# Slot rows in a ring of four buffers, loaded as 32-column blocks and turned on VectorE

**Profiler page.** How to read it: one execution, slowest core, us unless ns; L and a number is a source line. 1 busy time by engine, 2 the same in 40 slices (tenths; PEclk the granted TensorE clock), 3 DMA queues, 4 the chain that set the end, 5 groups by cost and what they waited for, 6 DMA issues and landing times. The chain is left out here.

```text
span 360.4 us, 4231 instructions
## 1 busy us (share of the span) xinstructions
PE 297.7 (83%) x1336; PEld 218.1 (61%) x1336; DVE 186.5 (52%) x448; ACT 122.0 (34%) x224; POOL 75.5 (21%) x91
## 2 busy tenths in 40 slices
PE   0363969898989898959992999979699999999980
PEld 0242858776878687748861665445456566677660
DVE  5989889988999899695201021212111322122210
ACT  6043736664666466102020122111112112121210
POOL 5815000000000000047520022214132323311311
PEclk9995899999999999998998799989999999999997
DMA  8999910000000003994258012453633132331121
GB/s 242 440 335 412 429 73 0 0 31 0 0 0 29 1 0 113 382 385 173 96 169 350 1 31 44 98 184 60 230 44 44 31 44 35 56 44 31 15 29 15
DMA packets 14993, 42.30 MB, mean 117 GB/s; under 512 B 1664, under 2 KB 12160, under 8 KB 13184
## 3 DMA queue, kind: packets, MB, share of 16 engines
q1 hardware_dynamic: 10032, 28.80, 22.0%
q0 software_dynamic: 4800, 13.14, 14.9%
q10 hardware_dynamic: 144, 0.14, 0.3%
HBM read 32.96 MB, written 9.12 MB: 117 GB/s over the span
## 5 line engine op out<-in xcount | busy, mean ns | idle before, releaser
L1135 PE MATMUL ps<-sb_x_t,sb_weights 128*128 128x256 f32 x320 | 73.2, 386 | 10.2 <-DVE sb_shared_act L824 10.2
L1228 PE MATMUL ps<-sb_weights,sb_slot_x_t 128*128 x192 | 74.6, 539 | 0.3 <-ACT sb_slot_x_t L680 0.3
L1135 PEld LDWEIGHTS ps<-sb_x_t,sb_weights 128*128 128x128 f32 x320 | 61.2, 194 | 20.4 <-DVE sb_shared_act L824 12.2
L1058 DVE TENSOR_TENSOR sb_shared_act<-sb_shared_act,ps 128x640 f32<-128x640 f32 x20 | 16.4, 822 | 105.3 <-PE ps L1228 88.2
L479 POOL DMA_INDIRECT out<-sb_weighted,sb_slot_token_idx x24 | 37.4, 1557 | 121.3 <-DVE sb_slot_token_idx L1074 64.9
L1228 PEld LDWEIGHTS ps<-sb_weights,sb_slot_x_t 128*128 128x128 f32 x192 | 36.6, 198 | 33.9 <-issue 33.1
L465 POOL DMA_INDIRECT slots<-sb_x_rows,sb_slot_idx x16 | 15.6, 977 | 129.8 <-DVE sb_slot_idx L995 125.2
L1146 PE MATMUL ps<-sb_weights,sb_shared_act 128*128 128x256 f32 x160 | 37.0, 383 | 5.4 <-DVE sb_shared_act L824 5.4
L676 ACT COPY sb_shared_act<-ps 128x640 f32<-128x640 f32 x20 | 13.9, 693 | 74.8 <-PE ps L1254 74.8
L1228 PE MATMUL ps<-sb_weights,sb_shared_act 128*128 x160 | 37.7, 382 | 0.9 <-ACT sb_shared_act L676 0.9
L1146 PEld LDWEIGHTS ps<-sb_weights,sb_shared_act 128*128 128x128 f32 x160 | 29.8, 190 | 11.6 <-DVE sb_shared_act L824 7.8
(11 more groups left out here) (188 smaller groups left out, 370.0 us busy)
## 6 DMA issues: line engine op xcount, KB each, us to landing
sb_weights<-wall SPq DMA_DIRECT2D x10, 1920.0 KB, 14.3
slots<-sb_zero_row SPq DMA_DIRECT2D x1, 2600.0 KB, 23.9
sb_slot_rows<-slots SPq DMA_DIRECT2D x20, 130.0 KB, 2.2
out<-sb_base_rows SPq DMA_DIRECT2D x4, 256.0 KB, 6.2
sb_weights<-fT SPq DMA_DIRECT2D x1, 768.0 KB, 5.9
sb_weights<-xT SPq DMA_DIRECT2D x1, 768.0 KB, 7.3
out<-sb_weighted,sb_slot_token_idx POOLq DMA_INDIRECT x24, 3.8
sb_weights<-fT SPq DMA_DIRECT2D x1, 256.0 KB, 3.5
```

What stands on the lines that cost most here:

```text
L1058: v.tensor_tensor(GA, SG, psGU[p][:, I:2 * I], ALU.mult).then_inc(s_ga_done, 1)
L1135: last = mm(PS[:, c % 4, g * T:(g + 1) * T], WE[:, E + j, a0:a0 + P], X2T[:, hc, :], start=(hc == 0), stop=(hc == CC - 1))
L1228: return mm(out_cols, lhsT, wflat[:, bass.ds(e * WCOLS + a0, n)], start=start, stop=stop)
```

**Timings so far.**

| | us |
|---|---|
| median of 3 runs | 363.44 (360.45 to 366.21) |
| profiled execution, its own time | 362.34 |
| its span | 360.4 |
| granted TensorE clock, mean | 0.961 |
| PE busy | 297.7 (83%) |
| DVE busy | 186.5 (52%) |
| ACT busy | 122.0 (34%) |
| POOL busy | 75.5 (21%) |

**Reference program.**

```python
scores = sigmoid(einsum('th,eh->te', xt, w_router))     # 1024 tokens, 8 experts
topk_w, topk_i = top_k(scores, 2); topk_w /= sum(topk_w)
gate = silu(einsum('th,eih->tei', xt, wg))              # h = 256, i = 640
up = einsum('th,eih->tei', xt, wu)
out = einsum('te,teh->th', comb, einsum('tei,ehi->teh', gate * up, wd))
out = out + shared_experts(xt)                          # two shared experts, every token
return x + out
```

**Patch.** There are four buffers in place of two. The x part of a tile's rows is loaded by eight DMAs, each into 32 partitions, in pieces of 32 columns, and the four extra numbers by a ninth. One VectorE transpose of 32 x 32 blocks then yields the turned tile, and TensorE's transposes and ScalarE's copy go. The gather of the second weights waits for the first four tiles' blocks. On VectorE the last batch's shared activations now stand ahead of the tables of experts.

```diff
@@ -49,6 +49,9 @@
         ORDER.append(at + NMIX - sum(m < at for m in MIXED_AT))
 NACC = NTILES + NMIX
 NYB = 4
+QUAD = 32
+NQ = P // QUAD
+NXS = 4
 SEG = T + 1
 W1 = CC * SEG + 1
 BEFORE_PROJECT = 6
@@ -174,9 +177,8 @@
     s_r_rw = sem("r_rw")
     s_xrc = sem("xrc")
     s_rows_done = sem("rows_done")
-    s_xs_a = sem("xs_a")
-    s_xs_b = sem("xs_b")
-    s_xt_done = sem("xt_done")
+    s_xs = [sem("slot_rows_%d" % i) for i in range(NXS)]
+    s_xm = [sem("slot_meta_%d" % i) for i in range(NXS)]
     s_xst_done = sem("xst_done")
     s_gate_done = sem("gate_done")
     s_up_done = sem("up_done")
@@ -227,7 +229,8 @@
     PARIN = sb("params_in", [P, NPAR + B * TD])
 
     PAR = sb("params", [P, 84])
-    XS = sb("slot_rows", [P, 2, ROW])
+    XS = sb("slot_blocks", [P, NXS, CC, NQ, QUAD])
+    XM = sb("slot_meta", [P, NXS, ROW - C])
     XST = sb("slot_x_t", [P, 2, CC, P])
     WT = sb("slot_weight", [P, NTILES])
     WM = sb("slot_weight_tmp", [P, NTILES])
@@ -340,7 +343,6 @@
     psI, psR, psL, psB = PS[:, 4, :], PS[:, 5, :], PS[:, 6, :], PS[:, 7, :]
     psGU = [flat[:, 0:3 * 512], flat[:, 3 * 512:6 * 512]]
     psA = flat[:, 6 * 512:6 * 512 + I]
-    psX = flat[:, 6 * 512 + I:6 * 512 + I + C]
     LOGC = TB * E
     CUMC, TOTC = 64, 64 + TT * E
 
@@ -380,16 +382,26 @@
         sp.dma_start(out_v[:, B - 2, :, :], BASE[:, :, :]).then_inc(s_out_stored, 16)
 
         sp.wait_ge(s_rows_done, 16 * 2 * TT)
+        blocks = slots.rearrange("(j q i) c -> j i q c", q=NQ, i=QUAD)
         tiles = slots.rearrange("(j p) c -> p j c", p=P)
-        xs = (s_xs_a, s_xs_b)
-        for t in range(2):
-            sp.dma_start(XS[:, t, :], tiles[:, ORDER[t], :]).then_inc(xs[t], 16)
+
+        def load_slots(t):
+            i, j = t % NXS, ORDER[t]
+            for r in range(NQ):
+                for cc in range(CC):
+                    c0 = cc * P + r * QUAD
+                    sp.dma_start(XS[r * QUAD:(r + 1) * QUAD, i, cc, :, :],
+                                 blocks[j, :, :, c0:c0 + QUAD]).then_inc(s_xs[i], 16)
+            sp.dma_start(XM[:, i, :], tiles[:, j, C:ROW]).then_inc(s_xm[i], 16)
+
+        for t in range(NXS):
+            load_slots(t)
         sp.wait_ge(s_base, B)
         sp.dma_start(out_v[:, B - 1, :, :], BASE[:, :, :]).then_inc(s_out_stored, 16)
-        for t in range(2, NTILES):
-            sp.wait_ge(s_xt_done, t - 1)
-            sp.wait_ge(s_w_done, t - 1)
-            sp.dma_start(XS[:, t % 2, :], tiles[:, ORDER[t], :]).then_inc(xs[t % 2], 16)
+        for t in range(NXS, NTILES):
+            sp.wait_ge(s_xst_done, t - NXS + 1)
+            sp.wait_ge(s_w_done, t - NXS + 1)
+            load_slots(t)
 
     @block.gpsimd
     def _(pool):
@@ -481,8 +493,8 @@
 
         pool.wait_ge(s_gi, 1)
         pool.wait_ge(s_down_done, B)
-        pool.wait_ge(s_xs_a, 16)
-        pool.wait_ge(s_xs_b, 16)
+        for i in range(NXS):
+            pool.wait_ge(s_xs[i], 16 * CC * NQ)
         for m in range(2):
             second_weights(m)
         k = 0
@@ -659,12 +671,6 @@
             tanh_gate(B - 1, c)
 
 
-        def slot_x(t, p):
-            act.wait_ge(s_xt_done, t + 1)
-            act.wait_ge(s_at_done, t - 1)
-            act.wait_ge(s_up_done, t - 1)
-            a.copy(XST[:, p, :, :].rearrange("p c n -> p (c n)"), psX).then_inc(s_xst_done, 1)
-
         def silu(t, p, first):
             act.wait_ge(s_gate_done, t + 1)
             if not first:
@@ -675,15 +681,10 @@
             act.wait_ge(s_at_done, t + 1)
             a.copy(GAT, psA).then_inc(s_att_done, 1)
 
-        for t, ps in ((0, psI), (1, psR)):
-            act.wait_ge(s_xt_done, t + 1)
-            a.copy(XST[:, t, :, :].rearrange("p c n -> p (c n)"), ps[:, 0:C]).then_inc(s_xst_done, 1)
         base_rows(B - 1, B)
         silu(0, 0, True)
         for t in range(1, NTILES):
             act_t(t - 1)
-            if t + 1 < NTILES:
-                slot_x(t + 1, (t + 1) % 2)
             silu(t, t % 2, False)
         act_t(NTILES - 1)
 
@@ -994,6 +995,9 @@
         dve.wait_ge(s_r_slot, 3)
         v.tensor_copy(SLI[:, :], SLF[:, :]).then_inc(s_sl_done, 1)
 
+        for c in range(NSH * IC):
+            shared_act(M, c)
+
         v.tensor_tensor(CMO[:, :, :], IOJ[:, 0:E, :], CFO[:, 1, :].unsqueeze(1).to_broadcast([P, E, E]),
                         ALU.is_ge).then_inc(s_r_ejo, 1)
         v.tensor_scalar(CFO[:, 0, :], CFO[:, 0, :], MIX[:, 0:1], None, ALU.add).then_inc(s_r_ct, 1)
@@ -1035,20 +1039,16 @@
                 v.tensor_copy(TI[HALF:P, k:k + 1], ZROW[HALF:P, ROW - 1:ROW])
                 v.tensor_copy(TI[0:HALF, k + 1:k + 2], ZROW[0:HALF, ROW - 1:ROW])
             k += 1 + (ORDER[t] < NMIX)
-        for c in range(NSH * IC):
-            shared_act(M, c)
-
-
-        xs = (s_xs_a, s_xs_b)
-
-        def weights(t, p):
-            j = ORDER[t]
-            dve.wait_ge(xs[p], 16 * (t // 2 + 1))
-            v.tensor_scalar(WM[:, t:t + 1], XS[:, p, C:C + 1], EJV[:, j:j + 1], XS[:, p, C + 2:C + 3], ALU.is_equal,
+
+
+        def weights(t):
+            i, j = t % NXS, ORDER[t]
+            dve.wait_ge(s_xm[i], 16 * (t // NXS + 1))
+            v.tensor_scalar(WM[:, t:t + 1], XM[:, i, 0:1], EJV[:, j:j + 1], XM[:, i, 2:3], ALU.is_equal,
                             ALU.mult).then_inc(s_w0_done, 1)
-            v.tensor_copy(TK[:, t:t + 1], XS[:, p, C + 3:C + 4]).then_inc(s_tk_done, 1)
+            v.tensor_copy(TK[:, t:t + 1], XM[:, i, 3:4]).then_inc(s_tk_done, 1)
             dve.wait_ge(s_w0_done, t + 1)
-            v.tensor_tensor(WT[:, t:t + 1], WM[:, t:t + 1], XS[:, p, C + 1:C + 2], ALU.add).then_inc(s_w_done, 1)
+            v.tensor_tensor(WT[:, t:t + 1], WM[:, t:t + 1], XM[:, i, 1:2], ALU.add).then_inc(s_w_done, 1)
 
         def gate_up(t, p):
             dve.wait_ge(s_sg_done, t + 1)
@@ -1073,10 +1073,22 @@
             else:
                 v.tensor_copy(TI[:, k:k + 1], TK[:, t:t + 1]).then_inc(s_y_done, 1)
 
+        def slot_x(t, p):
+            i = t % NXS
+            dve.wait_ge(s_xs[i], 16 * CC * NQ * (t // NXS + 1))
+            if t >= 2:
+                dve.wait_ge(s_up_done, t - 1)
+            v.transpose(XST[:, p, :, :].rearrange("p c n -> p (c n)"),
+                        XS[:, i, :, :, :].rearrange("p c q j -> p (c q j)")).then_inc(s_xst_done, 1)
+
+        for t in range(2):
+            slot_x(t, t % 2)
         dve.wait_ge(s_ejv, 1)
         for t in range(NTILES):
-            weights(t, t % 2)
+            weights(t)
             gate_up(t, t % 2)
+            if t + 2 < NTILES:
+                slot_x(t + 2, t % 2)
             if t:
                 weighted(t - 1, (t - 1) % 2)
         weighted(NTILES - 1, (NTILES - 1) % 2)
@@ -1196,17 +1208,9 @@
         for _ in range(6):
             mm(PS[:, 0, 0:T], IDENT[:, :], X2T[:, 0, :], start=True, stop=True)
 
-        for t, ps in ((0, psI), (1, psR)):
-            pe.wait_ge((s_xs_a, s_xs_b)[t], 16)
-            for cc in range(CC):
-                last = nc.tensor.transpose(ps[:, cc * P:(cc + 1) * P], XS[:, t, cc * P:(cc + 1) * P], IDENT[:, :])
-            last.then_inc(s_xt_done, 1)
-
-
         pe.wait_ge(s_ej_done, 1)
         pe.wait_ge(s_early_in, 16 * RES)
         pe.wait_ge(s_late_in, 16 * (E - RES))
-        xs = (s_xs_a, s_xs_b)
         wflat = WE[:, :, :].rearrange("p e n -> p (e n)")
 
         wb = (s_wb_a, s_wb_b)
@@ -1214,13 +1218,6 @@
         def expert(t):
             j = ORDER[t]
             return pe.value_load(EJI[0:1, j:j + 1], min_val=0, max_val=E - 1)
-
-        def slot_x(t, p):
-            pe.wait_ge(xs[p], 16 * (t // 2 + 1))
-            pe.wait_ge(s_xst_done, t)
-            for cc in range(CC):
-                last = nc.tensor.transpose(psX[:, cc * P:(cc + 1) * P], XS[:, p, cc * P:(cc + 1) * P], IDENT[:, :])
-            last.then_inc(s_xt_done, 1)
 
         def both(out_cols, lhsT, e, a0, n, m, ends):
             start, stop = ends
@@ -1265,10 +1262,7 @@
         pe.wait_ge(s_act_done, B * NSH * IC)
         gate_up(0, 0)
         pe.wait_ge(s_base, B)
-        pe.wait_ge(s_xst_done, 2)
         for t in range(1, NTILES):
-            if t + 1 < NTILES:
-                slot_x(t + 1, (t + 1) % 2)
             act_t(t - 1)
             gate_up(t, t % 2)
             down(t - 1, (t - 1) % 2)
```

**After the run.** Change in run time: -3.7%.

The kernel after takes 347.52 us (median of 4 runs, 346.64 to 349.85), the kernel before 361.94 us beside it (median of 4 runs, 360.22 to 366.21): a ratio of 0.963, 95% interval 0.954 to 0.971, or 14.4 us less. The profiled execution has a span of 346.3 us, at a mean granted clock of 0.968.

The account below looks back on a forecast made before the run. The prediction took TensorE as the bound, busy 90.1 of 91 us from 260 to 351 us. Gains of 12.1 + 3 + 4 = 19 us, less 5 us given back, took 363.4 us to about 350 us, range 341 to 368.

Parts of the forecast that it names:

- The waits and the clock: TensorE ahead of 260 us: four buffers remove all 12.1 us of waits for slot rows and some 3 us of low clock.
- The turn on VectorE: Tensor transposes, 0.22 us on TensorE in each of 18 tiles, become a mostly idle VectorE's operation: 4 us gained.
- The order of tables and shared activations: Shared activations ahead of the tables: TensorE ends that stage earlier but then waits for the rows, worth nothing.
- What is given back: 5 us lost: later second weights at the first mixed tile, 1 to 3 us; accumulates with little slack, 2 to 3 us.
- the serial accumulates: GpSimd's accumulates, about 4.5 us apart and 9.4 us behind a gather, leave little slack once TensorE runs earlier: 2 to 3 us.
- The issue of the second weights: After all four loads, 36 issues at 0.40 us put the second weights at about 197 us instead of 183.7.
- The way to the other side: Small packets at 0.12 us fill the DMA engines, 10.5 us a tile; end near 400 us; slower by over 2%: 0.17.

**Why the time fell by 14.4 us, and where the prediction was right.**

The main cause is the ring of four buffers. In the kernel before TensorE waited three times for a tile's rows, 12.1 us together, because a load was asked for only when one of two buffers came free, and it then took up to 10.2 us, behind the gathered second weights. With four buffers in the kernel before, and of the rest only the gather's wait for four tiles of rows, which did not hold it up, the kernel took 350.7 us against 362.1 us, and no wait for rows was left, though a load still took up to 10.5 us. With the rest of the change and two buffers it took 356.1 us, with all of it 347.5 us against 361.9 us. The two parts alone gain 11.4 and 6.1 us, more than the 14.4 us together, so they don't simply add up. The prediction's net gain was 14 us; its 350 us started from 363.4 us.

- **The waits and the clock (12.1 us and some 3 us expected).** Right. TensorE's last expert matmul ends 14.0 us earlier in the trace (337.0 against 351.0 us). With four buffers alone the stretch from the first load of rows to the last tile's transposes is 14.6 us shorter (153.4 against 168.0 us): 12.1 us are the waits, and the other 2.5 us fit the low clock. That the clock costs time is seen beside the longest wait: twelve matmuls took 6.10 us after it and 4.46 us a tile later, and the granted clock over 198 to 214 us was 0.85, against 1.00 now. The two levels are 1.2 and 2.4 GHz. By the Trainium skill, "TensorE: Matmul & The Clock Gate", the part on the HAM clock gate, an idle TensorE falls to 1.2 GHz; the trace agrees, with the lower clock behind a wait of 7.1 us.
- **The turn on VectorE (4 us expected).** Right as a size: an unmixed tile takes 7.00 us in place of 7.22, and a mixed one 7.3 us in place of 7.5. With the turn placed so that it stalls nobody, the stretch from the first load of rows to the last tile's transposes took 149.9 us, against 153.4 us with four buffers alone. The turn itself is cheap, 0.44 us for 128 x 256 floats. The Trainium skill, "VectorE: DVE Perf Modes", "The three transpose paths", says that this engine transposes blocks of 32 x 32 only; that is why the loads are cut to 32 columns, and here one such operation on the 32 loaded blocks gives the whole turned tile.
- **The order of tables and shared activations (nothing expected).** Near enough: with the old order the kernel took 349.4 us. TensorE ends the shared experts earlier and then waits 5.1 us for the first turned tile. An effect of up to 2 us is not ruled out.
- **What is given back (5 us expected).** The mechanism was wrong; this is the step that failed, and that its size came out all the same is luck. The prediction named two costs: the second weights, issued 14 us later, as late for the first mixed tile, and the serial accumulates as running out of slack. Neither holds anyone up. The first mixed tile starts at 206.9 us right behind the work before it, though its gather was issued only at 198.0 us, and neither TensorE nor VectorE waits for an accumulate. What costs is the order on VectorE, which the prediction did not name. The turn of tile 4 stands ahead of the weighting of tile 1. Its blocks arrive 12.7 us after the last of their eight issues, behind the gathers, and VectorE waits 7.5 us for them with a weighting in its queue that TensorE needs. TensorE waits 3.1 us and runs slow behind it, 4.8 us in all on that tile. With the turn moved behind the weighting the tile took 7.6 us in place of 12.4, and the kernel 344.6 us against 347.4 us beside it; the timed intervals overlap, and it is the traces that show the step.
- **The issue of the second weights (about 197 us expected).** The sum given does not reach its result: 36 issues at 0.40 us from 179.0 us end at 193.4 us, and with the 2.2 us of a landing make 195.6 us. Measured were 198.0 us, as an issue followed the other after 0.47 us.
- **The way to the other side (400 us).** The prediction's rival was that the many small packets would fill the DMA engines. It priced a packet at the 0.12 us of the parameter load. That load moves 0.14 MB in 144 packets, so its packets are of 1 KB and not of 128 bytes, and it ran beside four larger loads at the start of the kernel, at a DMA share of 0.78 over 1 to 5 us; how much of the 0.12 us was waiting no run shows. From 184 to 198 us, with no gather under way but in the last instant, the engines were busy 0.32 of 14 us, 72 us of their time, in which 29 loads of 144 packets passed, besides a store: at most 0.017 us a packet. A tile's nine loads are 1,296 packets and then 1.4 us on 16 engines, not 8.6. The Trainium skill, "DMA: Bandwidth & Descriptors", "Specifications", asks for 512 bytes or more for line rate; the trace agrees so far as the DMA share rises (0.44 against 0.29 over 265 to 300 us at 50 against 42 GB/s), but it does not reach the path: TensorE is busy all 35 of these 35 us in both kernels.

So beside four buffers the block loads and the turn on VectorE bring some 4 us and lose some 5 us. In the traces four buffers alone are worth as much: from the first load to the last tile's transposes they take 153.4 us, the whole change 153.9 us. The timed medians, 350.7 and 347.5 us, lie further apart, but the ratios to the kernel before, 0.966 and 0.963, have intervals that overlap. In the traces the rest pays only with the turn moved (149.9 us).

**What to carry to other kernels.**

Where an engine waits for loads that collide with a large gather, as here, first ask for them earlier, with more buffers, before the way they are loaded is changed. When an operation that waits for a DMA moves to another engine's in-order queue, look at what stands behind it there: put it behind all that the bottleneck needs soon. And take the price of a packet from packets of that size, in a stretch in which the DMA engines are not full.

**What the runs showed of the hardware.**

Back-to-back issues of the small loads on SyncE took 0.43 us each, 0.47 us from start to start. A load has 144 packets for 128 runs of data: the page of the profile counts 23,040 more packets on q1, which is 20 tiles x (9 - 1) x 144. The price of a packet of 128 bytes or less, at most 0.017 us of one engine, was seven times under the 0.12 us that the parameter load alone had suggested.

A load behind the gathers of second weights was late in either shape: whole rows, one DMA of 128 pieces, took up to 10.2 us from issue to landing in the kernel before, against a median of 2.2 us, and the blocks of tile 4 took 12.7 us from the last issue. Eight issues that otherwise take 3.7 us on SyncE took 8.1 us while the gathers ran.
